# Moving elementwise work between VectorE and GpSimd in a layered attention kernel, with a reordered first phase

## What was changed

In phase one TensorE does the gate's projections ahead of the value projection, VectorE and no longer ScalarE copies the values out of PSUM, the last of the 16 sums is made by VectorE and not by GpSimd, and the transposes of oT come ahead of the projection with Wg. In phase two GpSimd no longer adds the two halves of the squares (two operations a step), and VectorE sums all 64 per head and not 32. The second half of the probabilities is made by GpSimd behind the first and no longer by VectorE. The exponentials of the second half are kept in SBUF and no longer in PSUM.

```diff
@@ phase one, GpSimd
-            for i, (b, kk) in enumerate(LOOPS):
+            for i, (b, kk) in enumerate(LOOPS[:-1]):
                 pool.wait_ge(read_done, i + 1)
@@ phase one, TensorE
                 pe.wait_ge(turned_out, j + 1)
+                nc.tensor.matmul(bank(4 + j)[0:RANK, :], wgk1[:, :], xnT[:, j * BANK:(j + 1) * BANK],
+                                 start=True, stop=True).then_inc(proj, 1)
+            for j in range(NB):
+                pe.wait_ge(proj_out, j + 1)
+                nc.tensor.matmul(bank(j), wgk2[:, :], low[:, j * BANK:(j + 1) * BANK],
+                                 start=True, stop=True).then_inc(proj, 1)
+            for j in range(NB):
                 nc.tensor.matmul(bank(4 + j), wv[:, :], xnT[:, j * BANK:(j + 1) * BANK],
                                  start=True, stop=True).then_inc(proj, 1)
-            for j in range(NB):
-                nc.tensor.matmul(bank(j)[0:RANK, :], wgk1[:, :], xnT[:, j * BANK:(j + 1) * BANK],
-                                 start=True, stop=True).then_inc(proj, 1)
-            for j in range(NB):
-                pe.wait_ge(proj_out, 5 + j)
-                nc.tensor.matmul(bank(4 + j), wgk2[:, :], low[:, j * BANK:(j + 1) * BANK],
-                                 start=True, stop=True).then_inc(proj, 1)
...
             pe.wait_ge(read_done, len(LOOPS))
             for j in range(NB):
-                nc.tensor.matmul(bank(4 + j), wg[:, :], xnT[:, j * BANK:(j + 1) * BANK],
-                                 start=True, stop=True).then_inc(gmul_done, 1)
-            for j in range(NB):
-                if j % 2 == 0:
-                    pe.wait_ge(summed, len(LOOPS) - 1 + j // 2)
+                if j == 0:
+                    pe.wait_ge(summed, len(LOOPS) - 1)
+                if j == 2:
+                    pe.wait_ge(last_summed, 1)
                 for i in range(4):
                     t = 4 * j + i
                     last = nc.tensor.transpose(bank(j)[:, i * P:(i + 1) * P], oT[:, t * P:(t + 1) * P], ident[:, :])
                 last.then_inc(turned, 1)
+            for j in range(NB):
+                nc.tensor.matmul(bank(4 + j), wg[:, :], xnT[:, j * BANK:(j + 1) * BANK],
+                                 start=True, stop=True).then_inc(gmul_done, 1)
@@ phase one, ScalarE
-                nc.scalar.activation(vT[:, j * BANK:(j + 1) * BANK], bank(4 + j), ACT.Copy).then_inc(proj_out, 1)
...
@@ phase one, VectorE
+                dve.wait_ge(proj, NB + j + 1)
+                nc.vector.tensor_scalar(za[:, s], bank(j), bgk[:, 0:1], None, ALU.add).then_inc(z_ready, 1)
+            for j in range(NB):
                 dve.wait_ge(proj, 2 * NB + j + 1)
-                nc.vector.tensor_scalar(za[:, s], bank(4 + j), bgk[:, 0:1], None, ALU.add).then_inc(z_ready, 1)
+                nc.vector.tensor_copy(vT[:, j * BANK:(j + 1) * BANK], bank(4 + j)).then_inc(v_copied, 1)
...
+            last = len(LOOPS) - 1
+            dve.wait_ge(read_done, last + 1)
+            dve.wait_ge(summed, last - 1)
+            nc.vector.tensor_tensor(oT[:, LENGTH:2 * LENGTH], oT[:, LENGTH:2 * LENGTH], sq[:, last % 2, :],
+                                    ALU.add).then_inc(last_summed, 1)
@@ phase two, buffers
-    ex = sb("ex", [P, 8, KEYS])
+    ex = sb("ex", [P, 2, 8, KEYS])
...
     def exponents(half):
-        if half == 0:
-            return ex[:, :, :]
-        return bank(S_BANK + 1).rearrange("p (b k) -> p b k", k=KEYS)
+        return ex[:, half]
@@ phase two, GpSimd
                 if a.live:
-                    pool.wait_ge(k_squared, a.index * 2 + 2)
-                    halve_squares(0, k_halved)
-                    pool.wait_ge(q_squared, a.index * 2 + 2)
-                    halve_squares(1, q_halved)
...
                     nc.gpsimd.tensor_tensor(pn[:, 0:8, :], exponents(0),
                                             er[:, 0:8].unsqueeze(2).to_broadcast([P, 8, KEYS]),
                                             ALU.mult).then_inc(p_ready[0], 1)
+                    pool.wait_ge(sum_chain, t.index * 4 + 4)
+                    nc.gpsimd.tensor_tensor(pn[:, 8:BLOCKS, :], exponents(1),
+                                            er[:, 8:BLOCKS].unsqueeze(2).to_broadcast([P, 8, KEYS]),
+                                            ALU.mult).then_inc(p_ready[1], 1)
@@ phase two, VectorE
                 dve.wait_ge(max_ready, t.index * 2 + half + 1)
-                if half == 0:
-                    wait(dve, p_ready[0], t.index)
+                wait(dve, p_ready[half], t.index)
...
                     sums(t, 1)
                     reciprocals(t, 1)
-                    dve.wait_ge(sum_chain, t.index * 4 + 4)
-                    wait(dve, pt_done, t.index * 2)
-                    nc.vector.tensor_tensor(pn[:, 8:BLOCKS, :], exponents(1), over_keys(1, er),
-                                            ALU.mult).then_inc(p_ready[1], 1)
...
-                    dve.wait_ge(k_halved, a.index + 1)
-                    dve.wait_ge(q_halved, a.index + 1)
+                    dve.wait_ge(k_squared, a.index * 2 + 2)
+                    dve.wait_ge(q_squared, a.index * 2 + 2)
                     if first_half:
                         wait(dve, norm_chain, (a.pair - 1) * LINKS + 1)
-                    nc.vector.tensor_reduce(ss[:, a.seq, :], sqr[:, :, 0:HALF], AX_X, ALU.add).then_inc(ss_done, 1)
+                    nc.vector.tensor_reduce(ss[:, a.seq, :], sqr[:, :, :], AX_X, ALU.add).then_inc(ss_done, 1)
```

More of the change, by code:

```diff
@@ L176, in phase_one @@
     z_ready = sem("p1_z")
+    v_copied = sem("p1_v_copied")
+    last_summed = sem("p1_last_summed")
     act_self = sem("p1_act_self")
@@ L274, in _ @@
                 pe.wait_ge(turned_out, j + 1)
-                nc.tensor.matmul(bank(4 + j), wv[:, :], xnT[:, j * BANK:(j + 1) * BANK],
+                nc.tensor.matmul(bank(4 + j)[0:RANK, :], wgk1[:, :], xnT[:, j * BANK:(j + 1) * BANK],
                                  start=True, stop=True).then_inc(proj, 1)
             for j in range(NB):
-                nc.tensor.matmul(bank(j)[0:RANK, :], wgk1[:, :], xnT[:, j * BANK:(j + 1) * BANK],
+                pe.wait_ge(proj_out, j + 1)
+                nc.tensor.matmul(bank(j), wgk2[:, :], low[:, j * BANK:(j + 1) * BANK],
                                  start=True, stop=True).then_inc(proj, 1)
             for j in range(NB):
-                pe.wait_ge(proj_out, 5 + j)
-                nc.tensor.matmul(bank(4 + j), wgk2[:, :], low[:, j * BANK:(j + 1) * BANK],
+                nc.tensor.matmul(bank(4 + j), wv[:, :], xnT[:, j * BANK:(j + 1) * BANK],
                                  start=True, stop=True).then_inc(proj, 1)
@@ L286, in _ @@
                 base = 4 * (i % 2)
+                if i == 0:
+                    pe.wait_ge(z_ready, NB)
                 if i == 1:
-                    pe.wait_ge(z_ready, NB)
+                    pe.wait_ge(v_copied, NB)
                 if i >= 2:
@@ L341, in _ @@
                 act.wait_ge(proj, j + 1)
-                nc.scalar.activation(vT[:, j * BANK:(j + 1) * BANK], bank(4 + j), ACT.Copy).then_inc(proj_out, 1)
-            for j in range(NB):
-                act.wait_ge(proj, NB + j + 1)
-                nc.scalar.activation(low[:, j * BANK:(j + 1) * BANK], bank(j)[0:RANK, :],
+                nc.scalar.activation(low[:, j * BANK:(j + 1) * BANK], bank(4 + j)[0:RANK, :],
                                      ACT.Copy).then_inc(proj_out, 1)
@@ L434, in key_times_value @@
                                         ALU.mult).then_inc(krep_used, 1)
+            dve.wait_ge(v_copied, NB)
             key_times_value(0)
@@ L666, in phase_two @@
     k_sum, q_sum = sem("k_sum"), sem("q_sum")
-    k_halved, q_halved = sem("k_halved"), sem("q_halved")
     ss_done = sem("ss_done")
@@ L885, in add_turned @@
                                         ALU.add).then_inc(done, 1)
[L887 to L890, removed]
             def rest_of_weights(l, n, done):
@@ L963, in step @@
                     inverse_deviation(f)
-                if a.live:
-                    pool.wait_ge(k_squared, a.index * 2 + 2)
-                    halve_squares(0, k_halved)
-                    pool.wait_ge(q_squared, a.index * 2 + 2)
-                    halve_squares(1, q_halved)
                 if split and t.live:
```

## The computation

```python
x = x + _layernorm(gated_linear_attention(_layernorm(x)))   # phase one: x is (2, 1024, 128)
x = x + _layernorm(ffn_stack(_layernorm(x)))                # phase two
# phase one: per head, state = state * exp(gate) + v k^T ; out = state q ; layernorm, silu gate, Wout
# phase two, 6 layers:
def attn_layer(x, Wqkv, qs, ksc, Wo):        # 16 heads of 64, windows of 32 that look one window back
    q, k, v = heads(x @ Wqkv)
    q = l2norm(q) * qs
    k = l2norm(k) * ksc
    q, k = rotate(q), rotate(k)              # q * cos + rotate_half(q) * sin
    sim = q @ k^T * 8, masked                # 32 queries x 64 keys per window
    return softmax(sim) @ v @ Wo
x = attn_layer(shift_tokens(x), ...) + x
x = ffn_layer(shift_tokens(x), ...) + x      # layernorm, 128 -> 2 x 341, a * gelu(gate), 341 -> 128
```

## Baseline

| stretch of the span | length us | PE busy | DVE busy | ACT busy | POOL busy | PEclk |
|---|---|---|---|---|---|---|
| 0 to 60 us (phase one) | 60 | 43.05 | 38.40 | 21.23 | 24.18 | 0.94 |
| 60 to 120 us (phase one) | 60 | 43.46 | 52.51 | 2.39 | 51.34 | 0.94 |
| 120 to 180 us (end of one, start of two) | 60 | 28.02 | 45.94 | 14.39 | 31.81 | 0.68 |
| 900 to 1100 us (phase two) | 200 | 198.50 | 190.32 | 160.86 | 188.82 | 1.00 |
| 1300 to 1500 us (phase two) | 200 | 199.09 | 190.41 | 162.62 | 189.41 | 1.00 |

### Profiler output for the unedited kernel

How to read it: one execution, slowest core, us unless ns; L and a number is a source line. 1 busy time by engine, 2 the same in 40 slices (tenths; PEclk the granted TensorE clock), 3 DMA queues, 4 the chain that set the end, 5 groups by cost and what they waited for, 6 DMA issues and landing times.

```text
span 1701.4 us, 59958 instructions
## 1 busy us (share of the span) xinstructions
PE 1584.6 (93%) x24668; PEld 1246.0 (73%) x24668; DVE 1528.3 (90%) x2855; ACT 1234.7 (73%) x2304; POOL 1487.1 (87%) x1592
## 2 busy tenths in 40 slices
PE   6864699999999999999999999999999999999985
PEld 2332478887788777788877888878878877888873
DVE  4987799999999999999999999999999999999954
ACT  4012477788887878878788788787787887878863
POOL 2864999899999989999989999999999999999932
PEclk9987899999999999999999999999999999999997
DMA  5000011121121211212111212111211211211111
GB/s 157 0 1 3 14 45 55 43 58 43 51 62 43 70 42 30 59 55 70 55 30 46 67 40 73 43 45 42 58 55 55 58 42 31 70 43 42 38 29 34
DMA packets 48206, 80.76 MB, mean 47 GB/s; under 512 B 13428, under 2 KB 32258, under 8 KB 47810
## 3 DMA queue, kind: packets, MB, share of 16 engines
q1 hardware_dynamic: 47938, 76.94, 15.9%
HBM read 25.80 MB, written 1.05 MB: 16 GB/s over the span
## 4 chain that ended last, share of the span: by engine, by line
PE 65%; POOL 18%; issue 4%; DVE 3%; ACT 1%; POOLq 0%; DVEq 0%; ACTq 0%
PE PS L1027 13%; PE PS L1095 9%; PE PS L1208 8%; PE PS L1058 6%; PE PS L1041 6%; PE PS L1012 6%; PE PS L1014 5%; PE PS L1013 5%; POOL kq L917 5%; POOL kq L881 3%; POOL kq L884 3%; POOL sqr L889 3%; PE PS L1197 3%; PE PS L1046 2%; PE PS L1009 1%
## 5 line engine op out<-in xcount | busy, mean ns | idle before, releaser
L917 POOL TENSOR_TENSOR kq<-kq,inv 128x512 f32<-128x512 f32 x384 | 395.4, 1053 | 12.5 <-DVE inv L1439 10.0
L881 POOL TENSOR_TENSOR kq<-kq,kq_sin 128x512 f32<-128x512 f32 x192 | 251.5, 1310 | 37.3 <-DVE kq_sin L1413 37.3
L1413 DVE TENSOR_TENSOR kq<-PS,turn_tab 128x1024 f32<-128x1024 f32 x192 | 233.7, 1217 | 32.0 <-issue 15.3
L889 POOL TENSOR_TENSOR sqr<-sqr 128x512 f32<-128x512 f32 x192 | 243.1, 1286 | 5.9 <-ACT sqr L1243 5.5
L884 POOL TENSOR_TENSOR kq<-kq,kq_sin 128x512 f32<-128x512 f32 x192 | 247.0, 1287 | 0.0
L1285 ACT ACTIVATE pT<-PS 64x512 f32<-64x512 f32 x384 | 227.8, 593 | 21.9 <-PE PS L1027 14.9
L1012 PE MATMUL PS<-w_hi,x_hi 128*128 128x512 f32 x492 | 228.0, 463 | 11.9 <-ACT sqr L1243 11.0
L1413 DVE TENSOR_TENSOR kq_sin<-PS,turn_tab 128x1024 f32<-128x1024 f32 x192 | 233.0, 1214 | 0.0
L1243 ACT ACTIVATE sqr<-PS 128x512 f32<-128x512 f32 x384 | 207.7, 598 | 25.7 <-DVE kq_sin L1413 25.6
L1027 PE MATMUL PS<-ident,kq 128*128 128x128 f32 x1536 | 212.7, 274 | 3.7 <-ACT pT L1285 1.6
L1027 PEld LDWEIGHTS PS<-ident,kq 128*128 128x128 f32 x1536 | 176.9, 140 | 49.9 <-issue 26.6
(11 more groups left out here) (151 smaller groups left out, 3560.6 us busy)
## 6 DMA issues: line engine op xcount, KB each, us to landing
vs<-vn SPq DMA_DIRECT2D x96, 384.0 KB, 3.7
vs<-vn SPq DMA_DIRECT2D x94, 128.0 KB, 3.4
wkq<-in_Wqkv SPq DMA_DIRECT2D x12, 512.0 KB, 5.6
rope_in<-in_rope SPq DMA_DIRECT2D x48, 128.0 KB, 3.7
w_v<-in_Wqkv SPq DMA_DIRECT2D x6, 512.0 KB, 5.9
w_o<-in_Wo SPq DMA_DIRECT2D x6, 512.0 KB, 5.9
w<-in_W SPq DMA_DIRECT2D x6, 341.0 KB, 5.7
X<-in_x SPq DMA_DIRECT2D x2, 512.0 KB, 4.8
```

The source lines that it names most:

```text
L881: nc.gpsimd.tensor_tensor(whole[:, :, 0:HALF], whole[:, :, 0:HALF], sines[:, :, HALF:DH], ALU.add)
L889: nc.gpsimd.tensor_tensor(part[:, :, 0:HALF], part[:, :, 0:HALF], part[:, :, HALF:DH], ALU.add).then_inc(done, 1)
L917: nc.gpsimd.tensor_tensor(part, part, by.unsqueeze(2).to_broadcast([P, 8, DH]), ALU.mult).then_inc(hat, 1)
L1413: return nc.vector.tensor_tensor(dst, src, wide(turn_tab[a.par][:, n, c, :]), ALU.mult)
```

## On the chip

Slower: a run takes 0.89% more time than it did.

The kernel after took 1717.08 us (median of 4 runs, 1715.38 to 1718.06), the kernel before on the same chip 1700.82 us. The ratio is 1.0089 with a 95% interval of 1.0077 to 1.0102: slower by 0.9%. The profiled execution took 1716.43 us, its span is 1714.6 us.

What follows compares the result with a forecast made beforehand. The prediction took TensorE to bound phase two, busy 198.5 of 200 us. From 1700 us it took 8 off for phase one and added 18 for TensorE's waits: about 1709 us, range 1688 to 1726 us.

Steps and rivals of the forecast that it cites:

- The main cause: Phase two, second-half steps: TensorE waits about 0.5 us in each of 48 pairs for the second product, 15 to 24 us.
- Phase one: Before phase two: 4 us off at VectorE's wait for oT's transposes, another 4 us off the gate's path.
- The step that missed: Phase two, first-half steps: GpSimd gets to the probabilities early and nothing is lost.
- the discount: Phase two, second-half steps: some waits are below 0.5 us, so the sum took 18 us from 15 to 24.
- VectorE's list: Phase two: VectorE gains about 0.4 us a step, as much as it has idle beyond its chains' fixed gaps.
- GpSimd's relief: Phase two: GpSimd has 1.5 us less work a step, which TensorE mostly doesn't wait for.
- The other side: Faster kernel, 1689 us, chance 0.28: TensorE makes up the wait in later gaps, GpSimd's freed time shortens its chain stretches.

## Looking back

### Why the prediction was right in its direction, and where it missed

**The main cause, forecast and shown.** The prediction said that TensorE would wait about 0.5 us a pair, since the second half of the probabilities would be made behind the first on GpSimd and no longer beside it on VectorE. That is the main cause of the slower kernel. A pair of tiles takes two steps, a first-half and a second-half step, and the second one also holds the output projection. Measured: in second-half steps the transposes stop for 0.50 us between the two halves, and a pair of tiles takes 0.50 us longer, 23.6 us over 47 pairs. The product is ready 0.60 us later after its inputs than before: 0.35 us because it takes 1.04 us on GpSimd and 0.69 us on VectorE, and 0.25 us because it starts behind the first one. Three runs show that this wait makes the loss. With TensorE's order alone changed, so that half of the output projection runs in that gap, the kernel took 1702.2 us in place of 1717.1 us. With half of VectorE's sum of squares left out, which frees it of 1.07 us a step, the kernel took 1712.4 us, and with the second product then moved back to VectorE it took 1692.0 us: 20 us for the place of one product of a microsecond.

**Phase one.** The prediction counted 8 us off: 4 us from the gate's shorter path and 4 us from the sum that VectorE makes itself. Phase two starts 7.0 us earlier, and phase one's change by itself took 6 to 7 us off (1696.0 against 1702.0 us, ratio 0.9958). The parts: the first scan starts 4.1 us earlier, and VectorE's wait for the transposes of oT fell from 7.4 to 1.0 us. Of these 6.4 us, the sum on VectorE took back 1.9 and a wait for the last projection, grown from 0.4 to 1.9 us, another 1.5, so that 3 us are left where 4 were counted.

**The step that missed.** The prediction said that "in first-half steps GpSimd gets there early and nothing is lost", and it put the wait in second-half steps at 15 to 24 us, with 18 in the sum. In first-half steps the transposes stop too, for 0.15 us in the mean. Timeline of one such step of the kernel after:

```profile
923.78 1.04 POOL L975 TENSOR_TENSOR pn<-ex,er 128x512 f32<-128x512 f32 x1 [1.84 <-DVE er L1470]
...
924.78 1.04 POOL L979 TENSOR_TENSOR pn<-ex,er 128x512 f32<-128x512 f32 x1
...
925.39 1.15 PE L1031 MATMUL PS<-ident,pn 128*128 128x128 f32 x8
...
925.78 0.90 POOL L915 TENSOR_TENSOR x_lo<-XS,x_hi 128x128 fp32r<-128x128 f32 x1
...
926.73 0.50 PE L1016 MATMUL PS<-w_hi,x_hi 128*128 128x512 f32 x1 [0.20 <-POOL x_lo L915]
```

GpSimd does come early, and stands 1.84 us, but what it waits for is VectorE's reciprocal, and from there the two products take 2 us. Behind them stands the rounding of the next tokens, for which TensorE's weight loads then wait as well, in 9 of 77 steps. That these stops make the loss larger is not shown: with the gap of the second-half steps filled and half of VectorE's sum left out, a stop of 0.11 us stayed in first-half steps, and the first to last output projection took 1450.3 us, against 1449.0 us with phase one's change alone. The size was off by the discount: the sum took 18 us of 24, as some waits would be shorter, but the mean wait of 0.50 us in 48 second-half steps makes 24 us. The rest of the change cost 21 us over phase one alone (1717.1 against 1696.0 us). The other 5 us between 1709 and 1717 us are small differences: phase one gave 6 to 7 us and not 8, 1700 - 8 + 18 is 1710, and the kernel before was measured at 1700.8 and later at 1702.0 us.

**VectorE's list.** The prediction said that VectorE's 0.4 us more a step would just use up what it has idle. While TensorE waits, the list matters little: taking 103 us of sums off VectorE gained 5 us. It is a limit close by all the same: with TensorE's wait filled, the same relief took the time from the first to the last output projection from 1456.3 to 1450.3 us. The relief is 1.07 us a step, so what the change's own 0.4 us cost is not shown.

**GpSimd's relief.** The prediction gave it nothing, and in the kernel after most of it is waiting: 1.5 us of work less in each step became 139.1 us of waiting for the reciprocal, where it had been 19.5 us. It is worth a little once nothing else is lost. With the halvings left out, nobody summing their half and the second product on VectorE, the kernel took 1692.0 us, 4 us less than with phase one's change alone, and the first output projection started at 215.2 and not at 222.1 us. The exponentials of the second half lie in SBUF in the one and in PSUM in the other, so the 4 us are not the halvings' alone.

**The other side.** The strongest way to a faster kernel was that TensorE makes up the wait in its later gaps. It does so in small part: a pair grew by 0.50 us, where the stops between the transposes come to 0.65 us a pair.

**Why the busy share doesn't show it.** TensorE's matmul busy time in the 1200 us fell only from 1188.9 to 1181.6 us, 0.6%, while a pair grew by 1.6%. The weight loads fell from 966.5 to 952.1 us, 1.5%. The Trainium skill, Trainium Kernel Development and Optimization, section Performance Expectations, calls matmul busy time a bad metric for how close a kernel is to its roofline, because matmuls are pipelined, and names the weight loads' busy share as one of two good ones; this case's trace agrees: the weight loads fell by nearly as much as the pair grew.

### What to carry to other kernels

Two results that are needed one after the other may be made on two engines at the same time; putting both on the idler engine makes the second one wait for the first, and take as long as that engine takes for it, however much time that engine has over. Ask when each input of the bounding engine is ready, and how much of its own work is left until it asks for it: here 0.1 us of slack met 0.6 us of delay, 48 times. Where such a wait is found, see first whether the waiting engine has work further down its list that it can do there: changing the order of two groups of matmuls took back 15 of 21 us.

### What the runs showed of the hardware that was not expected

VectorE's product took 692 ns with the exponentials in PSUM. With them in SBUF and the same reciprocals it took 845 ns, in all 78 steps looked at, while GpSimd's subtraction for the next tokens, which ran beside it, took 904 ns in the mean and not 458. The Trainium skill, GPSIMD Engine Reference, section Specifications, says that GpSimd's SBUF interfaces are shared with VectorE and contended by VectorE instructions with two SBUF inputs; the traces agree. They also show what the contention looks like. Timeline of a second-half step of the run with half the sum left out and the second product on VectorE:

```profile
908.62 1.04 POOL L975 TENSOR_TENSOR pn<-ex,er 128x512 f32<-128x512 f32 x1 [1.88 <-DVE er L1466]
...
909.36 0.84 DVE L1604 TENSOR_TENSOR pn<-ex,er 128x512 f32<-128x512 f32 x1
909.62 0.90 POOL L915 TENSOR_TENSOR x_lo<-XS,x_hi 128x128 fp32r<-128x128 f32 x1
```

GpSimd's product ends at 909.66 and VectorE's 0.55 us later. In all 96 steps of that run this is 0.546 to 0.550 us: it looks as if VectorE's operation got no further while GpSimd's runs. GpSimd's subtraction, which begins beside it, ends in turn 0.31 to 0.32 us after VectorE's. So VectorE's product takes what is left of GpSimd's current operation and 0.55 us more. VectorE's subtraction for the split weights, which has two SBUF inputs of the same size, does the same in both kernels: it ends 0.545 to 0.566 us after the GpSimd operation that ran when it began. It fell from 1255 to 799 ns in the mean of 10, since 0.49 to 0.96 us of that operation were left before and 0.25 us after. The last sum of phase one took 1933 ns on VectorE: 849 ns until GpSimd's running sum ended, and 1084 ns more. VectorE's product of the same size with one operand in PSUM takes 1.2 us.
